# Row scatters ahead of slot 33: waits on TensorE's layers in place of memsets, and longer memsets behind it

### What does this kernel compute?

```python
def layer0(x, u, v, b, W, fc_bias):            # per batch of 512 tokens, 16 batches
    z1 = einsum('bfi,bir->bfr', x, v) / 512
    z  = einsum('bfr,bor->bfo', z1, u) / 16
    y  = einsum('bfi,oi->bfo', x, W) + fc_bias + z + b
    return gelu(y)

def ffn(x, w_router, b_router, w1, b1, w2, b2): # 16 experts, each token goes to 4
    prob = softmax(xf @ w_router + b_router)
    _, idx = top_k(prob, 4)
    h = relu(einsum('nd,ebd->neb', xf, w1b) + b1b)
    y = einsum('neb,ebd,ne->nd', h, w2b, mask) + b2

out = x + ffn(layer0(x, ...))
```

### What does the change do?

`rest` after a row scatter is left out up to and with slot 32 (s is the slot in which the rows are placed). All row scatters now wait, ahead of the first and of the third of four, for a layer (from slot 64 on for an expert product). REST, the length of every large memset of `rest`, goes from 256 to 320 floats. The last line adapts a count of memsets.

```diff
-REST = 256
+REST = 320
@@ place_rows(b, q)
+                s = 4 * b + q + 7
                 for k in range(TOPK):
+                    if k % 2 == 0 and s < SLOTS:
+                        pool.wait_ge(p_w, s + k // 2 - (b == 0))
+                    elif k % 2 == 0:
+                        pool.wait_ge(p_f1, s + k // 2 - LAG - 1)
                     pool.indirect_dma_start(
                         out=xg, out_offset=bass.IndirectOffsetOnAxis(ap=ix[:, row_buffer(b), q, k:k + 1], axis=0),
                         in_=grows[row_buffer(b)][:, q, :], in_offset=None).then_inc(s_sc[row_buffer(b)][q], 16)
-                    rest(4 * b + q + 7, REST)
+                    if s > LAG + 2:
+                        rest(s, REST)
@@ presplit_w2(e)
-                    dve.wait_ge(g_pace, 4 * SLOTS + 4 * (SLOTS + 5 - LAG))
+                    dve.wait_ge(g_pace, 4 * (SLOTS + 4 - LAG) + 4 * (SLOTS + 5 - LAG))
```

### What does the profiler show before the change?

The page is one execution under the profiler, slowest core; times in us unless marked ns, Lnnn a source line. Parts: engine busy times, 40 slices in busy tenths (PEclk is TensorE's granted clock), DMA queues, the critical chain, the costliest instruction groups (busy, mean ns, idle before and its releaser), DMA issues.

```text
span 1157.5 us, 18682 instructions
## 1 busy us (share of the span) xinstructions
PE 873.7 (75%) x4940; PEld 685.2 (59%) x4940; DVE 834.7 (72%) x2028; ACT 581.2 (50%) x1061; POOL 699.6 (60%) x1039
## 2 busy tenths in 40 slices
PE   8988988999999999999999877999999930000000
PEld 7766666777777677777776656788888830000000
DVE  4555556677766766777667876878999859987777
ACT  6544455666566665766565755766776620000000
POOL 1588887787888788888888787555555540000000
PEclk9999998999999999999999988999999975555555
DMA  6798688888889788788878787889987689999998
GB/s 186 268 330 303 237 297 278 285 294 290 285 290 305 266 305 288 272 293 306 292 259 309 255 295 239 283 300 337 334 299 244 214 309 424 426 427 430 425 432 371
DMA packets 103240, 355.39 MB, mean 307 GB/s; under 512 B 29833, under 2 KB 29833, under 8 KB 92384
## 3 DMA queue, kind: packets, MB, share of 16 engines
q1 hardware_dynamic: 59616, 217.22, 54.5%
q0 software_dynamic: 43424, 136.89, 30.2%
q10 hardware_dynamic: 96, 0.10, 0.0%
HBM read 200.47 MB, written 169.65 MB: 320 GB/s over the span
## 4 chain that ended last, share of the span: by engine, by line
PE 60%; DVE 13%; DMA 12%; issue 7%; ACT 4%; another core or an unknown queue 3%; ACTq 1%; POOL 1%; SPq 0%; DVEq 0%; POOLq 0%
PE lay L1166 11%; PE hid L1287 11%; PE yps L1320 11%; DMA w2l<-yt 9%; PE trn L1272 9%; PE hid L1292 5%; DVE stx L1018 3%; PE hid L1152 2%; PE trn L1187 2%; PE lay L1320 2%; ACT gsb L628 2%; DMA outT<-ys 2%; PE lay L1272 2%; PE rps L1204 1%
## 5 line engine op out<-in xcount | busy, mean ns | idle before, releaser
L548 POOL DMA_INDIRECT yt<-ys,ids x218 | 224.6, 1030 | 104.0 <-issue 43.3
L528 POOL DMA_INDIRECT xg<-grow,ix x224 | 222.4, 993 | 86.0 <-DVE ix L877 51.1
L803 DVE TENSOR_TENSOR gsb<-trn,gsb 128x512 fp32r<-128x512 f32 x239 | 162.4, 687 | 144.0 <-ACT gsb L628 85.3
L1166 PE MATMUL lay<-w2l,xs 128*128 128x512 f32 x768 | 192.9, 401 | 0.0
L1166 PEld LDWEIGHTS lay<-w2l,xs 128*128 128x128 f32 x768 | 143.7, 191 | 30.0
L1272 PE MATMUL trn<-idf,gr 128*128 128x128 f32 x956 | 146.0, 276 | 18.7 <-issue 8.6
L628 ACT ACTIVATE gsb<-trn 128x512 fp32r<-128x512 f32 x239 | 142.6, 597 | 28.7 <-PE trn L1272 22.2
L1272 PEld LDWEIGHTS trn<-idf,gr 128*128 128x128 f32 x956 | 115.1, 141 | 58.7 <-DVE gsb L803 18.2
L1287 PE MATMUL hid<-gsb,w1c 128*128 128x512 f32 (+1 forms) x576 | 138.7, 385 | 4.2 <-ACT gsb L628 3.9
L512 POOL MEMSET w2l<- 128x256 f32 x412 | 139.3, 338 | 0.1
L656 ACT ACTIVATE hv<-hid,b1c 128x512 f32<-128x512 f32 (+1 forms) x94 | 52.6, 584 | 153.5 <-PE hid L1292 86.5
(11 more groups left out here) (229 smaller groups left out, 1717.3 us busy)
## 6 DMA issues: line engine op xcount, KB each, us to landing
gr<-xg SPq DMA_DIRECT2D x49, 1056.0 KB
xs<-yt SPq DMA_DIRECT2D x16, 2048.0 KB, 19.5
w2l<-yt SPq DMA_DIRECT2D x15, 2048.0 KB, 19.8
gr<-xg SPq DMA_DIRECT2D x45, 528.0 KB
stx<-xT SPq DMA_DIRECT2D x64, 256.0 KB, 4.2
outT<-ys SPq DMA_DIRECT2D x31, 512.0 KB, 20.4
xg<-xrow SPq DMA_DIRECT2D x16, 528.0 KB
w2f<-xrow SPq DMA_DIRECT2D x16, 512.0 KB
```

Of the source, the lines that this page charges most:

```text
L528: pool.indirect_dma_start(out=xg, out_offset=bass.IndirectOffsetOnAxis(ap=ix[:, row_buffer(b), q, k:k + 1], axis=0), in_=grows[row_buffer( ...
L548: pool.indirect_dma_start(out=yt, out_offset=bass.IndirectOffsetOnAxis(ap=ids[:, j % 8, c:c + 1], axis=0), in_=yss[result_buffer(j)][:, c, ...
L803: dve.tensor_tensor(gsb[:, :, LO, c * P:(c + 1) * P], turned[TURN_BANK[n]][:, :].rearrange("p (k t) -> p k t", k=KC), gsb[:, :, HI, c * P: ...
L1166: pe.matmul(lay[s % 2][:, :], xs[:, b % 2, k, h, cols], wls[:, k, a, :], start=(k == 0 and a == HI and h == HI), stop=False)
```

### What were the times without the change?

| | |
|---|---|
| time, median of three (lowest to highest) | 1165.79 us (1162.34 to 1168.81) |
| the profiled execution's own time / its span | 1159.32 us / 1157.5 us |
| TensorE, VectorE, ScalarE, GpSimd busy | 75%, 72%, 50%, 60% |

### What was expected?

GpSimd's scatters with memsets were taken to bound the kernel ahead of slot 30; a 10 us gain, less 0 to 2 and 2 to 3 us for longer memsets, was put at 7 to 8 us net: 1158 us (1149 to 1168).

### What happened to the run time?

Run time went up by 0.94%.

The changed kernel took 1172.16 us (median of 24 runs, 1164.9 to 1180.67), the kernel before 1161.39 us in as many runs beside it (1154.05 to 1170.81; its first three gave the 1165.79 above). The ratio is 1.0094, with a 95% interval of 1.0069 to 1.012: slower by 0.9%. All ratios here are of fast runs alone and not of the medians beside them, which matters most where the kernel before took 1193.29 us, since five of its 13 runs there were slow (the quotient of the medians is up to 0.6% lower). The profiled execution of the changed kernel has a span of 1170.7 us against 1157.5 us.

A forecast was written before the change was run, and what follows sets the result against it.

The forecast's parts named there:

- GpSimd sets the pace ahead of slot 30: Ahead of slot 30, GpSimd's 16 scatters with memsets, 23.4 us a batch, were taken to limit TensorE's batches at 23.2 us.
- Without the memset a scatter costs about 1.1 us: Row scatters on GpSimd ahead of slot 30: 1.1 us in place of 1.46, a batch 18 us, under TensorE's 19.4.
- The longer memsets cost 2 to 5 us: GpSimd's longer memsets: 0 to 2 us from 200 to 600 us, 2 to 3 us between 647 and 695 us.
- A gain of 10 us: Early batches without memsets: 1 us for two batches, about 9 us for the three to four behind, 10 us in all.
- The new waits leave slack: Waits on layers before scatters: with three row buffers they leave gelu slack; behind slot 33 those layers are already done.
- The way to the other side: Paired scatters without a gap hold up loads; irregular steady slots fall to GpSimd's pace, 13 us: 1172 us; slower, chance 0.13.

### Why was the prediction wrong?

The prediction was 1158 us (1149 to 1168) and faster; the kernel took 1172.16 us, 0.9% slower than before. Its start was the median of three runs, 1165.79 us, where 24 runs gave 1161.39: 4.4 us that made the miss look smaller, not larger.

**The main cause.** Leaving out the memsets between the row scatters ahead of slot 33 made TensorE's semaphore increments arrive late. Without them GpSimd issues a scatter every 1.27 us in place of 1.46; VectorE then got TensorE's increment 2.7 to 3.7 us behind the recorded end of the products, in each of five batches; TensorE in turn stood still for 2.5 to 3.8 us and came back at 1.2 GHz, at which the twelve matmuls of a layer took 4.58 us in place of 2.89. A batch took 25.9 us in place of 22.4, 17 us over five batches. With the early memsets put back, at 320 floats and with everything else of the change kept, a batch took 20.5 us and the kernel 1154.62 us (on another chip, on which the kernel before took 1193.29). On one and the same chip, with memsets of 256 and the new waits, leaving them out took the kernel from 1167.99 to 1185.77 us, and a batch from 21.9 to 26.1 us. On the other chip, leaving out three of four took it from 1154.62 to 1182.51 us. With the early memsets left out alone, without the new waits, a batch took 33.2 us and the kernel 1231.62 us.

**"GpSimd sets the pace ahead of slot 30": the step that failed.** GpSimd's 23.4 us for a batch's 16 scatters matched the 23.2 us between two batches of TensorE, and it had no gap but issuing; I took the match for the limit. One pair of batches was too few: the mean of the five from batch 2 to 7 is 22.4 us, less than GpSimd needs. With memsets of 320 floats everywhere and nothing else changed, GpSimd needs 24.3 us for a batch's scatters, more than before, and TensorE's batches came 20.1 us apart, less than before. With three row buffers GpSimd could fall behind. What went away with the longer memsets was late increments: all engines together had 27.5 us of waits without a recorded releaser between 44 and 144 us before, and none with 320 floats.

**"Without the memset a scatter costs about 1.1 us": mis-sized.** It took 1.27 us (0.96 and a gap of 0.30 us, where the gap had been 0.17), so a batch's 16 take 20.3 us and not 18.

**"The longer memsets cost 2 to 5 us": wrong in sign.** I priced only GpSimd's time. (A gain of 10 us less 2 to 5 is also 5 to 8 us and not the 7 to 8 of the forecast.) Memsets of 320 alone took the kernel from 1160.44 to 1148.02 us (ratio 0.989, 0.982 to 0.9959), and going from 256 to 320 within the changed kernel took the ratio from 1.0223 to 1.0094. GpSimd's time had a price in one place: with memsets of 320 alone TensorE lost 6.6 us between 160 and 180 us, 6.0 of them waiting for a tile of gathered rows, whose read had waited for GpSimd's scatters.

**"The new waits leave slack": half right.** Where memsets stand they are mostly met when GpSimd comes to them (with the waits alone it waited 0.3 us for layers up to 200 us, and 6.0 us from there to 600). Without memsets they help: 1.062 without them, 1.0223 with them. They break up the run of 16, as GpSimd waits there for layers whose increments are late themselves (8.5 us of such waits from 44 to 144 us in the changed kernel). Yet the waits alone gave 1.0083 (1.0043 to 1.0124), at a place that no profile showed.

**The way to the other side** named a time of 1172 us, which is what came, by luck, since its mechanism was another: loads held up on full DMA engines by scatters without a gap, and GpSimd's pace in the steady stage. It named the scatters without a gap, but not what they held up. Full DMA engines alone do nothing of the kind: with memsets of 320 the DMA share was 0.98 to 1.00 from 60 to 100 us, and no increment was late. And the steady stage gained: from batch 7 to the last layer the changed kernel was 9.4 us faster than before.

Added up from the ratios, against 1160 us: waits +8.3 parts in a thousand, early memsets out +14.0 (from 1.0083 to 1.0223), longer memsets -12.9 (from 1.0223 to 1.0094), in all +9.4. The last two are differences of ratios that are known to 7 parts either way (1.0223) and 3 or 4 (the others), and the sum holds in this order only: without the new waits, leaving out the early memsets cost 62 parts.

### What carries over to other kernels?

Don't read an engine as the limit because its period equals that of another: ask what its buffers let it fall behind by, and try it slower. When an engine goes on well after the recorded end of the matmul it waited for, and the profile names no releaser, count these gaps before tuning anything else; here their sum ordered eight kernels by the length of a batch, but for two with nearly the same sum (27.5 and 28.6 us). A pause between indirect DMAs that looks like waste can be what keeps them from delaying others, and it is sized by trying: 0.06 us more behind each indirect DMA was worth 1.1%.

### What did the runs show of the hardware?

- Increments of TensorE's semaphores came up to 11.8 us after the matmul's recorded end while GpSimd issued indirect scatters of 128 rows every 1.27 us, 2.7 to 3.7 us where waits on layers broke the run up, and on time at 1.52 us between scatters. In the longest case they came 0.6 us behind the last increments of the scatters, when the DMA engines had come to rest. Only the notice was late and not the work: there three increments came within 0.15 us, though the matmuls of the last two take 0.64 and 0.66 us. In the changed kernel an increment of ScalarE came on time while one of TensorE was outstanding. What the scatters and TensorE's increments share is not known.
- The effect is steep: 1.46 us between scatters (memsets of 256) left 27.5 us of such waits in a stretch of 100 us, 1.52 us (320) left none on the first chip and 10.5 us, with the new waits, on the second. Whether the mean pitch counts or the gap behind each scatter is open, and so is whether a gap made otherwise than by a memset does the same.
- The chips differ: the kernel before took 1160.44 us on one and 1193.29 us on another, while the two kernels with memsets of 320 behind every scatter took 1148.02 on the first and 1154.62 on the second, each in runs that lay within 3.5 us. That the gap of 33 us comes of late increments is likely but not shown, since the second chip gave no trace of the kernel before.
